# Reordering the loads of a four-layer attention kernel

## The diff under test

All loads and the two stores become named steps, issued by a list, LOAD_ORDER, as the other engines' work already is. The list has another order than before: among others the key weights and context of the first cross-attention ahead of x; "rows" ahead of pieces 0, 1 and 3; the context copies (cc) and key masks (km) later; the pieces k24 to k31 among the wq and wo weights. Each load that overwrites something now carries its own wait. On TensorE the first self-attention steps name the wait for l0_w_qkv where they use it. The steps of the four compute engines keep their order; their lists are only wrapped anew.

```diff
+LOAD_ORDER = """
+ck ctxT x ident cols parity l0_w_qkv k2 k4 cv sm rows k0 k1 k3 l0_w1 l0_w_ao k5 k6 l0_w2 l0_w_q l0_w_co k10 cm k11 k7 k12 k14 k8 l1_q_w km k9 l1_k_w
+k15 k13 l1_mlp_w1 k16 l1_v_w l1_out_w k20 k22 k21 cc k23 k17 k18 l1_mlp_w2 k24 k19 wo04 k25 wq06 wo06 wq04 wo02 wq02 wo00 k28 wq00 wq01 k29 k26 wo03
+wo07 wq05 wo05 wq03 k30 k27 wo01 l3_maa_w1 wq07 l3_decay_w1 wq12 wq16 wo12 wq14 l3_decay_w2 wq10 l2_w_fc1 wo13 wo14 wo16 wq11 wo10 wq15 spread wo15
+wo11 k31 l2_w_fc2 wq13 wo17 wq17 head_mean l3_Wk start_state l3_Wv l3_Wr l3_Wg l3_maa_w2 l3_Wo l3_ffn_Wk select l3_ffn_Wr l3_ffn_Wv out0 out1
 """
...
@@ -300,82 +310,107 @@
                              ).then_inc(done(f"slots{n % SLOTS // 2}_loaded"), 16)
 
             rows_of = lambda t: t.rearrange("(u p) d -> p u d", p=P)
-            sp.dma_start(tiles(stream[0]), rows_of(dram["x"])).then_inc(done("x_loaded"), 16)
-            sp.dma_start(ident, dram["ident"]).then_inc(done("constants_loaded"), 16)
-            sp.dma_start(ctxT, dram["ctxT"]).then_inc(done("ctxT_loaded"), 16)
             cross_weights = dram["l0_w_kv"].rearrange("p (k m) -> p k m", k=DC)
-            sp.dma_start(w["l0_w_kv"][:, :, 0:DIM], cross_weights[:, :, 0:DIM]).then_inc(done("cross_key_weights_loaded"), 16)
-            sp.dma_start(cols, dram["cols"]).then_inc(done("constants_loaded"), 16)
-            sp.dma_start(parity, dram["parity"]).then_inc(done("constants_loaded"), 16)
-            load(["l0_w_qkv"], "l0_w_qkv_loaded")
-            sp.dma_start(w["l0_w_kv"][:, :, DIM:], cross_weights[:, :, DIM:]).then_inc(done("cross_value_weights_loaded"), 16)
-            for b in range(PER_TILE):
-                sp.dma_start(self_mask[b * SEQ:(b + 1) * SEQ, :], dram["self_mask"]).then_inc(done("self_mask_loaded"), 16)
-            piece(0)
-            piece(1)
-            load(["l0_w_ao", "l0_w_q", "l0_w_co"], "l0_w_attend_loaded")
-            sp.dma_start(rows, dram["rows"].partition_broadcast(P)).then_inc(done("rows_loaded"), 16)
-            sp.dma_start(cross_mask, rows_of(dram["cross_mask"])).then_inc(done("cross_mask_loaded"), 16)
-            for n in range(2, SLOTS):
-                piece(n)
-            load(["l0_w1", "l0_w2"], "l0_mlp_loaded")
-            for c in range(DC):
+
+            def loaded(tile, source, signal):
+                def step():
+                    sp.dma_start(tile, source).then_inc(done(signal), 16)
+                return step
+
+            def weights(name, signal):
+                return lambda: load([name], signal)
+
+            def self_masks():
+                for b in range(PER_TILE):
+                    sp.dma_start(self_mask[b * SEQ:(b + 1) * SEQ, :], dram["self_mask"]).then_inc(done("self_mask_loaded"), 16)
+
+            def context_copies():
+                for c in range(DC):
+                    for m in range(MINE):
+                        at = c * TOKENS + CONTEXT_AT[m] * SEQ
+                        sp.dma_start(srcT[:, c, m, 0, :], dram["ctxT"][:, at:at + SEQ]).then_inc(done("srcT_context_loaded"), 16)
+
+            def key_masks():
                 for m in range(MINE):
-                    at = c * TOKENS + CONTEXT_AT[m] * SEQ
-                    sp.dma_start(srcT[:, c, m, 0, :], dram["ctxT"][:, at:at + SEQ]).then_inc(done("srcT_context_loaded"), 16)
-            for m in range(MINE):
-                u, b = divmod(m, PER_TILE)
-                sp.dma_start(key_mask[b * SEQ:(b + 1) * SEQ, u, :], dram["key_mask"][m:m + 1, :].partition_broadcast(SEQ)).then_inc(done("key_mask_loaded"), 16)
-            load(["l1_k_w"], "l1_k_w_loaded")
-            load(["l1_q_w", "l1_v_w", "l1_out_w"], "l1_attend_loaded")
-            load(["l1_mlp_w1", "l1_mlp_w2"], "l1_mlp_loaded")
+                    u, b = divmod(m, PER_TILE)
+                    sp.dma_start(key_mask[b * SEQ:(b + 1) * SEQ, u, :], dram["key_mask"][m:m + 1, :].partition_broadcast(SEQ)).then_inc(done("key_mask_loaded"), 16)
 
             def wide_weights(a, p):
-                sp.dma_start(wq[:, p], dram[f"wq{a}"][:, p * PIECE:(p + 1) * PIECE].rearrange("p (c m) -> p c m", c=DC)).then_inc(done(f"wq{p // 2}_loaded"), 16)
+                def step():
+                    if a:
+                        sp.wait_ge(done("wide_queries"), p + 1)
+                    else:
+                        sp.wait_ge(done("outputs_in_psum"), 3 * TILES)
+                    sp.nop()
+                    sp.dma_start(wq[:, p], dram[f"wq{a}"][:, p * PIECE:(p + 1) * PIECE].rearrange("p (c m) -> p c m", c=DC)).then_inc(done(f"wq{p // 2}_loaded"), 16)
+                return step
 
             def wide_out_weights(a, p):
-                sp.dma_start(wo[:, 2 * p:2 * p + 2, :], dram[f"wo{a}"][:, p * PIECE:(p + 1) * PIECE].rearrange("p (h m) -> p h m", m=DIM)
-                             ).then_inc(done(f"wo{p // 2}_loaded"), 16)
-
-
-            for n in range(SLOTS, len(STREAM) * PAIRS):
-                piece(n)
-            sp.wait_ge(done("outputs_in_psum"), 3 * TILES)
-            sp.nop()
-            for p in range(PAIRS):
-                wide_weights(0, p)
-            for p in range(PAIRS):
-                wide_out_weights(0, p)
-            sp.wait_ge(done("stream"), 5)
-            sp.nop()
-            load(MLP_WEIGHTS, "l2_mlp_loaded")
-            load(thin_weights, "l3_thin_loaded")
-            sp.dma_start(spread, dram["spread"].rearrange("p (c m) -> p c m", c=DC)).then_inc(done("l3_thin_loaded"), 16)
-            sp.dma_start(head_mean, dram["head_mean"]).then_inc(done("l3_thin_loaded"), 16)
-            sp.dma_start(start_state, dram["start_state"].rearrange("p (c b d) -> p c b d", c=DC, d=HEAD8)).then_inc(done("l3_thin_loaded"), 16)
-
-            for p in range(PAIRS):
-                sp.wait_ge(done("wide_queries"), p + 1)
-                sp.nop()
-                wide_weights(1, p)
-            sp.wait_ge(done("wide_folded"), 1)
-            for p in range(PAIRS):
-                sp.wait_ge(done("wide_projected"), p + 1)
-                sp.nop()
-                wide_out_weights(1, p)
-
-            sp.wait_ge(done("ahead_filled"), UNITS)
-            sp.nop()
-            load(square_weights, "l3_square_loaded")
-
-            sp.wait_ge(done("wide_queries"), 2 * PAIRS)
-            sp.nop()
-            load(late_weights, "l3_thin_loaded")
-            sp.dma_start(select, dram["select"].rearrange("p (q c m) -> p q c m", q=4, c=DC)).then_inc(done("l3_thin_loaded"), 16)
-            for u in range(TILES):
-                sp.wait_ge(done("output_made"), u + 1)
-                sp.nop()
-                sp.dma_start(x_out[u * P:(u + 1) * P, :], tiles(stream[1])[:, u, :]).then_inc(done("stored"), 16)
+                def step():
+                    if a:
+                        sp.wait_ge(done("wide_folded"), 1)
+                        sp.wait_ge(done("wide_projected"), p + 1)
+                    else:
+                        sp.wait_ge(done("outputs_in_psum"), 3 * TILES)
+                    sp.nop()
+                    sp.dma_start(wo[:, 2 * p:2 * p + 2, :], dram[f"wo{a}"][:, p * PIECE:(p + 1) * PIECE].rearrange("p (h m) -> p h m", m=DIM)
+                                 ).then_inc(done(f"wo{p // 2}_loaded"), 16)
+                return step
+
+            def in_second_region(tile, source, signal):
+                def step():
+                    sp.wait_ge(done("stream"), 5)
+                    sp.nop()
+                    sp.dma_start(tile, source).then_inc(done(signal), 16)
+                return step
+
+            def in_ring(name):
+                def step():
+                    sp.wait_ge(done("ahead_filled"), UNITS)
+                    sp.nop()
+                    load([name], "l3_square_loaded")
+                return step
+
+            def in_query_weights(tile, source):
+                def step():
+                    sp.wait_ge(done("wide_queries"), 2 * PAIRS)
+                    sp.nop()
+                    sp.dma_start(tile, source).then_inc(done("l3_thin_loaded"), 16)
+                return step
+
+            def stored(u):
+                def step():
+                    sp.wait_ge(done("output_made"), u + 1)
+                    sp.nop()
+                    sp.dma_start(x_out[u * P:(u + 1) * P, :], tiles(stream[1])[:, u, :]).then_inc(done("stored"), 16)
+                return step
+
+            chunked = lambda n: dram[n].rearrange("p (k m) -> p k m", m=w[n].shape[2])
+            steps = {"x": loaded(tiles(stream[0]), rows_of(dram["x"]), "x_loaded"), "ident": loaded(ident, dram["ident"], "constants_loaded"),
+                     "ctxT": loaded(ctxT, dram["ctxT"], "ctxT_loaded"), "cols": loaded(cols, dram["cols"], "constants_loaded"),
+                     "parity": loaded(parity, dram["parity"], "constants_loaded"),
+                     "ck": loaded(w["l0_w_kv"][:, :, 0:DIM], cross_weights[:, :, 0:DIM], "cross_key_weights_loaded"),
```

(59 more changed lines are left out.)

## The program it belongs to

```python
# layer 0
x = x + attention(ln(x), ln(x), self_mask) @ w_ao          # q, k, v from w_qkv
x = x + attention(ln(x), context, cross_mask) @ w_co       # q from w_q; k, v from w_kv
x = x + gelu(ln(x) @ w1 + b1) @ w2 + b2
# layer 1: latents = x, h = concat(context, latents)
out = rmsnorm(attention(latents, h, key_mask) @ out_w + x)
x = gelu(out @ mlp_w1 + mlp_b1) @ mlp_w2 + mlp_b2 + x
# layer 2: 16 heads of 128, one learned key and value per head
x = x + wide_attention(ln(x), context; wq1, wk1, wv1) @ wo1
x = x + wide_attention(ln(x), context; wq2, wk2, wv2) @ wo2
x = x + gelu(ln(x) @ w_fc1 + b_fc1) @ w_fc2 + b_fc2
# layer 3: low-rank mixes of x and its token shift, then a scan over 64 tokens
a = k_t[:, :, :, None] * v_t[:, :, None, :]
out = einsum('bhk,bhkd->bhd', r_t, u * a + s);  s = a + w_t[:, :, :, None] * s
x = x + groupnorm(out) * g @ Wo.T
x = x + sigmoid(xr @ ffn_Wr.T) * (square(relu(xk @ ffn_Wk.T)) @ ffn_Wv.T)
```

## Baseline

| | |
|---|---|
| median of 3 runs | 365.08 us (363.88 to 366.36) |
| profiled execution, slowest of 8 cores | span 367.0 us (cores 355.6 to 367.0) |
| TensorE matmul (PE) busy | 316.9 us, 86% |
| VectorE / ScalarE / GpSimd busy | 158.9 / 111.7 / 54.0 us |
| chain of waits: PE, DVE, ACT, issue, DMA, POOL | 72%, 16%, 4%, 3%, 2%, 2% |
| DMA | 32.96 MB, 29.5% of 16 engines' span |
| DMA by fortieth of the span (9.2 us each), GB/s | 132 290 312 233 285 249 88 31 86 30 0 29 74 72 31 216 270 155 196 59 59 38 216 37 0 158 75 2 131 2 0 3 0 0 2 0 0 2 0 29 |

### One profiled run, no edit

One profiled execution on the slowest core, in us unless ns is written; L12 is line 12 of the kernel. 1 busy time (PEld: TensorE's weight loads), 2 busy tenths in 40 slices (PEclk: granted clock), 3 DMA queues, 4 the chain that ended last, 5 costly groups with the idle time before them and its releaser, 6 DMA issues.

```text
span 367.0 us, 6424 instructions; the slowest of 8 cores (355.6 to 367.0 us)
## 1 busy us (share of the span) xinstructions
PE 316.9 (86%) x2626; PEld 256.9 (70%) x2626; DVE 158.9 (43%) x347; ACT 111.7 (30%) x309; POOL 54.0 (15%) x86
## 2 busy tenths in 40 slices
PE   0889876989899798998899959999979999976996
PEld 0677755878787676866788747788657856864775
DVE  2337428330239723034444243353330135499563
ACT  0236323325124824233333312434214022210501
POOL 4032016020200000030000030000120006072110
PEclk9999989899999999999999999999999888885888
DMA  5997973121002218745111710620300000000000
GB/s 132 290 312 233 285 249 88 31 86 30 0 29 74 72 31 216 270 155 196 59 59 38 216 37 0 158 75 2 131 2 0 3 0 0 2 0 0 2 0 29
DMA packets 17293, 32.96 MB, mean 90 GB/s; under 512 B 3824, under 2 KB 5744, under 8 KB 16368
## 3 DMA queue, kind: packets, MB, share of 16 engines
q1 hardware_dynamic: 17264, 32.55, 29.5%
HBM read 32.28 MB, written 0.26 MB: 89 GB/s over the span
## 4 chain that ended last, share of the span: by engine, by line
PE 72%; DVE 16%; ACT 4%; issue 3%; DMA 2%; POOL 2%; SPq 0%; DVEq 0%
PE bank L1464 8%; PE bank L1527 8%; PE bank L1449 7%; PE bank L1322 6%; PE bank L1193 5%; PE bank L1447 4%; PE bank L1569 4%; PE bank L1341 4%; DVE kv L1102 3%; PE bank L1515 3%; PE bank L1483 3%; PE bank L1335 2%; PE bank L1200 2%; DMA first_weights<-in_l_w_kv 2%; PE bank L1186 2%
## 5 line engine op out<-in xcount | busy, mean ns | idle before, releaser
L1449 PE MATMUL bank<-ring,ctxT 128*128 128x256 f32 x128 | 33.9, 409 | 2.3 <-ACT kv L658 2.3
L1447 PE MATMUL bank<-ctxT,ring 128*128 128x256 f32 x128 | 31.8, 397 | 4.2 <-DVE front L888 1.6
L1464 PE MATMUL bank<-hT,first_weights 128*128 128x256 f32 x128 | 32.2, 395 | 0.0
L1527 PE MATMUL bank<-first_weights,front 128*128 128x256 f32 x128 | 30.7, 383 | 1.6 <-ACT front L682 1.6
L1447 PEld LDWEIGHTS bank<-ctxT,ring 128*128 128x128 f32 x128 | 24.5, 199 | 8.5 <-DVE front L888 1.8
L1449 PEld LDWEIGHTS bank<-ring,ctxT 128*128 128x128 f32 x128 | 24.9, 201 | 7.4 <-ACT kv L658 3.8
L1569 PE MATMUL bank<-ident 128*128 128x128 f32 x146 | 23.9, 316 | 7.1 <-DVE kv L1102 4.7
L1569 PEld LDWEIGHTS bank<-ident 128*128 128x128 f32 x146 | 19.4, 160 | 12.6 <-DVE kv L1102 6.0
L1527 PEld LDWEIGHTS bank<-first_weights,front 128*128 128x128 f32 x128 | 23.3, 190 | 5.3 <-ACT front L682 2.6
L1464 PEld LDWEIGHTS bank<-hT,first_weights 128*128 128x128 f32 x128 | 23.9, 195 | 4.0 <-issue 0.4
L945 DVE TENSOR_TENSOR stream<-bank,with_bias 128x512 f32<-128x512 f32 x7 | 4.8, 692 | 50.0 <-PE bank L1341 28.5
(11 more groups left out here) (207 smaller groups left out, 550.0 us busy)
## 6 DMA issues: line engine op xcount, KB each, us to landing
ring<-in_wk SPq DMA_DIRECT2D x16, 256.0 KB, 4.0
ring<-in_wv SPq DMA_DIRECT2D x16, 256.0 KB, 4.0
first_weights<-in_wq SPq DMA_DIRECT2D x16, 256.0 KB, 5.1
first_weights<-in_wo SPq DMA_DIRECT2D x16, 256.0 KB, 7.1
first_weights<-in_l_w SPq DMA_DIRECT2D x2, 1024.0 KB, 14.9
second_weights<-in_l_mlp_w SPq DMA_DIRECT2D x2, 1024.0 KB, 10.8
second_weights<-in_l_w_fc SPq DMA_DIRECT2D x2, 1024.0 KB, 8.1
rows<-in_rows SPq DMA_DIRECT2D x1, 1024.0 KB, 10.2
```

The costliest lines, as they stand in the source:

```text
L1447: last = matmul(half(bank, part), weights[:, k, part * WIDE:(part + 1) * WIDE], in_order(k), start=(k == 0), stop=(k == DC - 1))
L1449: last = matmul(half(bank, part), context[:, k, part * P:(part + 1) * P], weights[:, k, :], start=(k == 0), stop=(k == DC - 1))
L1464: last = matmul(half(Q, e), wq[:, p, k, e * WIDE:(e + 1) * WIDE], h(k), start=(k == 0), stop=(k == DC - 1))
L1527: last = matmul(half(Y, u), wide_oT[p % 2][:, u, e, :], wo[:, 2 * p + e, :], start=(p == 0 and e == 0 and u == 0), stop=False, skip_group_ ...
```

## Expected

TensorE was taken to carry 72% of the chain of waits and loads only 2%. Sum: 365.1 - 1.4 (start) + 0.3 (piece 9) + 0.6 (pieces 25 and 31) = 364.6 us, 8 in 10 between 361.6 and 367.6.

## On the chip

New time over old: 1.0183, so slower.

The changed kernel took 371.68 us (median of 4 runs, 369.84 to 372.70) and the kernel before 364.87 us (4 runs, 363.88 to 366.36). The ratio is 1.0183, with a 95% interval of 1.0131 to 1.0234: the new order of the loads makes the kernel slower by about 1.8%.

The account below looks back on a forecast made before the run.

Parts of the forecast that it names:

- Piece 31 lands at about 219 us: After the seventh projection (209.3 us): issued about eighth, landing about 219 us, wanted at 218.66; 0.6 us allowed with piece 25.
- The first matmuls start 2.9 us earlier: Kernel start: key weights and context land sooner, x later at 8.8 us; self-attention keys at 14.0 instead of 15.40; gain 1.4 us.
- The key masks delay piece 9: Around 53 to 57 us: four key-mask loads ahead of piece 9 make it land about 57 us; 0.3 us lost.
- Piece 25 just in time: Behind the third attention (133 us): lands about 137.5 us, before matmuls at 137.84; 0.6 us allowed with piece 31.
- Second region and square matrices stay covered: Late weights (second region, square matrices): loads stay far ahead of their use; no cost in the sum.
- The strongest way to slower: Transfers queued from 133 us, or those ahead of piece 31, land 2 to 3 us late; with piece 9, about 369 us.

## Review

### Why the prediction was wrong

The prediction was 364.6 us with a range of 361.6 to 367.6 and a chance of 0.80 for no change over 1%; measured were 371.68 us beside 364.87, a ratio of 1.0183 (1.0131 to 1.0234): 6.8 us slower where 0.5 us faster was forecast.

The main cause of the measured outcome is one load. Piece 31 of the streamed weights, 256 KB for the last ring slot, moved from far ahead of its use to the end of a burst of loads that one event releases (the seventh projection of the first wide attention), some 9 us before TensorE wants it for unit 33, one of the blocks of matmuls that it computes ahead for layer 2. On seven of eight cores TensorE stands still until it lands. The stretch around unit 33, from the transposes to the unit's second half, took 4.67 to 4.77 us on every core before and takes 7.3 to 11.3 us on those seven. With that one load moved back ahead of the burst and everything else of the new order kept, the kernel took 368.11 us beside 365.60, a ratio of 1.0065 (1.0035 to 1.0094): about 1.2 of the 1.8 points are its own. On that same chip the kernel with the piece late and the first four loads as before took 373.66 us, some 5.5 us more.

Point by point:

- **Piece 31 lands at about 219 us, wanted at 218.66, so 0.3 us late, within an allowance of 0.6 us for it and piece 25 together.** This is the step that failed most. The mechanism was named rightly, and the size was wrong by more than ten times: the stretch grew by 4.0 us in the median of the cores (2.5 to 6.5 us on seven, nothing on one), not by 0.3. The estimate had 9.7 us from the release to the landing. Core 5 shows the release at 215.97 us, the issue at 219.26 and the landing 9.8 us later, at 229.06: 13.1 us. Over the eight cores release to landing took 8.7 to 14.9 us, median 12.5. From issue to landing alone the piece took 5.4 to 11.5 us, median 9.0, where the rows of before gave 4.0 as the median of pieces that mostly had less ahead of them. With the piece put directly behind the first load of the same release, ahead of the other six, it landed 3.2 to 5.4 us after its issue (median 4.4), no core waited, and the kernel took 367.78 us, ratio 1.0055 (1.0032 to 1.0079). So the release came early enough, and the six loads ahead of the piece made it late. The Trainium skill ("DMA: Bandwidth & Descriptors", Queues, rings and completion order) says that each DMA engine consumes the descriptors of one ring in ring order. By that rule a load issued last in a burst is started last, and the landing times of 4.4 and 9.0 us (medians) agree.
- **The wait was priced as idle time only.** On core 0 the stretch grew from 4.76 to 11.26 us, by 6.5 us: 5.35 us of it because unit 33 starts later, and 1.15 us because the matmuls from there to its second half run slower. The medians over the cores are 3.2 and 1.1 us. TensorE's clock was low here in the kernel before too, behind the 3.71 us for which it waits for the transposes' input in both kernels: 0.50, the 1.2 GHz level, on core 0 from 216.61 to 218.50 us, and 0.79 from there to 220.57. With the wait the low clock lasts longer. After the change it was 0.57 in the 6.15 us from the transposes to unit 33 and 0.50 in the 3.67 us behind them, and is back at 1.00 from 230 us on. The Trainium skill ("TensorE: Matmul & The Clock Gate", Part 1) calls the throttled clock the default state that activity releases, which agrees with these rows. Unit 33's four matmuls and the eight behind them, on core 0 before and after:

```profile
216.61 1.92 PE L1449 MATMUL bank<-ring,ctxT 128*128 128x256 f32 x4
218.32 2.42 PE L1464 MATMUL bank<-hT,first_weights 128*128 128x256 f32 x8
```

```profile
224.83 2.04 PE L1485 MATMUL bank<-ring,ctxT 128*128 128x256 f32 x4 [5.49 <-DMA ring<-in_wv]
226.67 3.44 PE L1500 MATMUL bank<-hT,first_weights 128*128 128x256 f32 x8
```

The two windows after the change are these (length, busy us of PE, PEld, DVE, ACT, POOL, then granted clock, DMA share, GB/s):

```profile
218.68:224.83 6.15, 0.66 (x5) 0.45 (x5) 0.54 (x1) 0.56 (x1) 0.32 (x2) 0.57 0.84 269
224.83:228.50 3.67, 3.67 (x9) 2.92 (x10) 0.00 (x0) 0.00 (x0) 0.00 (x0) 0.50 0.24 96
```

- **The first matmuls start 2.9 us earlier, x lands at about 8.8 us, keys at about 14.0 us: 1.4 us gained.** This step failed too. The landings were right in kind (the context at 5.02 and x at 7.78 us on core 5), and the keys started at 11.8 to 12.8 us over the cores, against 12.9 to 15.4 before. But the 9.61 and 15.40 us that the estimate started from were those of the core that started last; by the medians of the cores (13.2 and 12.4 us) the keys gained 0.8 us. And little more was to be had: the query, key and value weights of the self-attention stand seventh in both orders, and on six of eight cores their landing is now the last thing that the keys' first weight load waited for, where before it was so on none. On core 5:

```profile
12.46 5.48 PEld L1228 LDWEIGHTS bank<-hT,first_weights 128*128 128x128 f32 x16 [1.12 <-DMA first_weights<-in_l_w_qkv]
```

Nor did the gain reach the next step. The sixteen matmuls of keys and queries took 3.69 us on seven of eight cores before and 5.1 to 6.5 us on six of eight after. The first scores start at 21.3 us instead of 20.8 (medians of the cores): 0.4 us lost instead of 1.4 gained. In the other traces these medians are 20.5, 20.5 and 21.1 us with the new start and 20.8, 21.0 and 21.8 with the old one, so one execution says little. On two of the six slow cores the granted clock accounts for the slow matmuls: it was 0.72 over them on core 3 and 0.68 on core 7, and 3.69 us divided by these gives the 5.1 and 5.4 us that they took. On the other four, core 5 among them, the record says 1.00 while they ran at 0.56 to 0.68 of their pace, so there a low clock is an inference from the pace. What makes it low is not shown. TensorE now stops between the first matmuls and the transposes (1.83 us on core 5), where before it went straight on; but with the old order in the new code three of eight cores took 5.2 to 5.5 us too, without such a stop, and with piece 31 right behind the first load of its release one core had a stop of 1.14 us and kept 3.69 us. With the first half of the new order alone (loads up to piece 19) the kernel took 367.43 us beside 368.04, ratio 0.9993 (0.9962 to 1.0024): no gain to be measured.
- **The key masks delay piece 9, 0.3 us.** Small, as said, though the four issues took 2.53 us instead of the 7.93 that were reckoned with. One core of eight waited there, 1.34 us, in a gap that absorbed it.
- **Piece 25 just in time.** It came late on three of eight cores, by 0.26, 0.39 and 2.02 us. That is the size foreseen on two of them and over three times the allowance on the third.
- **Second region and square matrices stay covered.** Right: no matmul waited for them on any core.
- **The strongest way to slower: the transfers ahead of piece 31 land 2 to 3 us later than reckoned, and with piece 9 the kernel ends at about 369 us.** For piece 31 this is what happened: it landed 2.8 us later after its release than reckoned in the median of the cores (1.0 us earlier on one, up to 5.2 us later), and the kernel took 371.68 us. A slowdown of over 1% was given too small a chance, 0.11.

The waits that each load now carries are not a cause: with the old order written in the new code the kernel took 366.34 us beside 365.60, ratio 1.0007 (0.9979 to 1.0034). Putting back only the first four loads left the loss whole: 373.66 us, ratio 1.0212 (1.0158 to 1.0266).

What stays open is the rest of 0.65% that the new order had with piece 31 early. The first half of the new order and the second half of it (with piece 31 early), each alone, came out at 0.9993 and at 1.0011 (0.9985 to 1.0038), on another chip, on which the kernel before was slower (368.04 us). The rest may need both halves, or may depend on the chip.

The traces show a stretch where part of it lies, 1.1 to 2.4 us on most cores. From the transposes at about 80 us to those at about 132 us all eight cores took 52.0 us in the kernel before and with the old order in the new code. Six cores of the changed kernel took 53.1 to 54.3 us there, and all eight took 53.3 to 54.4 us with piece 31 early. At the start of this stretch the new order issues the copies of the context, three pieces of wk and the second MLP weights of layer 1 (1 MB), where the old one moves next to nothing (7 GB/s or less from 84 to 92 us on every core before, 177 to 215 after), and on the six slower cores of the changed kernel the granted clock falls to 0.81 during or right behind that burst. Core 4 of the changed kernel, then of the old order in the new code (columns as in the two windows above; the last three are the clock, the DMA share and GB/s):

```profile
84.00:92.00 8.00, 8.00 (x38) 7.04 (x38) 0.00 (x0) 2.52 (x7) 0.00 (x0) 1.00 0.63 210
92.00:104.00 12.00, 10.53 (x42) 8.71 (x42) 2.92 (x6) 1.23 (x3) 2.49 (x2) 0.81 0.05 13
```

```profile
84.00:92.00 8.00, 8.00 (x39) 7.04 (x38) 0.00 (x0) 3.06 (x8) 0.00 (x0) 1.00 0.01 2
92.00:104.00 12.00, 10.44 (x51) 8.99 (x50) 3.68 (x8) 1.22 (x3) 2.49 (x2) 1.00 0.07 22
```

On the other chip the first half of the new order had the same burst (165 to 223 GB/s), kept a clock of 1.00 on all eight cores and took 52.0 us. So the loss there goes with the new order on one chip and not on the other; that the burst causes the lower clock is not shown. Late in the kernel the traces differ by more than the order: from 280 to 320 us the clock was 0.82 or 0.83 on four of eight cores before and 0.96 to 1.00 after, but it was 0.96 to 1.00 with the old order in the new code as well.

### What to carry to other kernels

When a load moves behind a wait in an in-order queue, count the bytes released by that same wait ahead of it, and price its landing by the slowest core's backlog, not by the median of lone loads of that size. A load that is small, wanted first and free to go early belongs ahead of every burst. A wait of TensorE of a few microseconds is to be priced with the slow matmuls behind it (here 3.2 and 1.1 us), and a first matmul that starts earlier is worth little if the next input is now what TensorE stops for. An estimate that starts from one core's rows is to be held against the other cores first: here that core had started 2 us later than the median.

### What was not expected of the hardware

The same 256 KB load at the same place of the list took between 5.4 us (core 3) and 11.5 us (core 0) from issue to landing, with the same burst around it, and so a core lost nothing or up to 6.5 us in that stretch. On some cores the issues stretched as well: SyncE needed 0.42 us for piece 31 on core 3, and 1.23 and 2.09 us on cores 0 and 5. Core 7 took 11.0 us to the landing with an issue of 0.42 us, so the two do not go together everywhere.
